# A selective-scan recurrence with its states stored in rows of (state, batch), and B's diagonal made by GpSimd

### Which function is being tuned?

```python
def step(state, inp):                       # state: (B 16, D_INNER 256, D_STATE 16)
    x_t, dt_t, B_t, C_t = inp
    dA = jnp.exp(jnp.clip(dt_t[:, :, None] * A[None], -10.0, 10.0))
    dB = dt_t[:, :, None] * B_t[:, None, :]
    state = jnp.clip(state * dA + x_t[:, :, None] * dB, -10.0, 10.0)
    y_t = jnp.einsum('bdn,bn->bd', state, C_t) + D * x_t
    return (state, y_t)
_, ys = jax.lax.scan(step, state0, (tm(x_in), tm(dt), tm(Bm), tm(Cm)))
```

### What was edited?

The two operands of the feed matmul change places, so that the fed input, and with it the state, lies with (state, batch) in the partitions and (group, channel) in the columns. The decays are still computed with channels in the partitions; TensorE now turns them, four transposes a step, and VectorE reads the turned decays from PSUM. The state needs no turning: it is itself the moving operand (256 columns) of the product with C, whose eight columns are the weights, done for four steps at once into partitions 0, 32, 64 and 96 of one PSUM tile. The result is copied to SBUF, turned back by four transposes for four steps, and copied into `y`. B's diagonal is made by GpSimd. `copy_turned` on ScalarE is gone.

```diff
-        states = st.sb("states", [P, W, HF, L])
-        kept = st.sb("kept", [P, HF, L])
-        moved = st.sb("moved", [P, HF, L])
-        turned_sb = [st.sb(f"turned_sb{i}", [P, HF * GR, P]) for i in range(2)]
-        feed_ps = [st.ps(f"feed_ps{i}", [P, HF, L]) for i in range(4)]
-        turn_ps = [st.ps(f"turn_ps{i}", [P, HF * GR, P]) for i in range(2)]
-        y_ps = [st.ps(f"y_ps{i}", [P, HF, W, NBATCH]) for i in range(2)]
...
-                for hf in range(HF):
-                    for n in range(2):
-                        p = t % 4 + n
+                for g in range(GR):
+                    for p in (t % 4, t % 4 + 1):
                         r = slice(32 * p, 32 * p + 32)
-                        mm = pe.matmul(feed_ps[p][:, hf, :], tok[r, v, hf * P:(hf + 1) * P],
-                                       b_blk[v % 2][r, 2 * h:2 * h + 2, :, :].rearrange("p g n b -> p (g n b)"), start=True, stop=True)
+                        mm = pe.matmul(feed_ps[p][:, g, :], b_blk[v % 2][r, 2 * h + g, :, :].rearrange("p n b -> p (n b)"),
+                                       tok[r, v, 0:D], start=True, stop=True)
                 mm.then_inc(sem("fed"), 1)
 
             def turn(t):
-                pe.wait_ge(sem("stepped"), t + 1)
+
+                if t % W == 0:
+                    pe.wait_ge(sem("expd"), 2 * (t // W) + 2)
                 if t >= 2:
-                    pe.wait_ge(sem("turn_copied"), t - 1)
-                for hf in range(HF):
-                    for g in range(GR):
-                        mm = pe.transpose(turn_ps[t % 2][:, GR * hf + g, :], states[:, t % W, hf, g * P:(g + 1) * P],
-                                          consts["ident"][:, :])
+                    pe.wait_ge(sem("mult_done"), t - 1)
+                for g in range(GR):
+                    for hf in range(HF):
+                        mm = pe.transpose(decay_ps[t % 2][:, g, hf * P:(hf + 1) * P],
+                                          decay[t // W % 2][:, hf, t % W, g * P:(g + 1) * P], consts["ident"][:, :])
                 mm.then_inc(sem("turned"), 1)
 
-            def read(t):
-                pe.wait_ge(sem("turn_copied"), t + 1)
-                if t == 0:
+            def read(q):
+                pe.wait_ge(sem("stepped"), QUAD * (q + 1))
+                if q == 0:
                     pe.wait_ge(sem("c_ready"), 1)
-                if t % W == 0 and t >= 2 * W:
-                    pe.wait_ge(sem("y_copied"), t // W - 1)
-                for hf in range(HF):
-                    for g in range(GR):
-                        mm = pe.matmul(y_ps[t // W % 2][:, hf, t % W, g * B8:(g + 1) * B8], turned_sb[t % 2][:, GR * hf + g, :],
-                                       c_blk[:, g * SEQ + t, :], start=True, stop=True)
+                    pe.wait_ge(sem("y_set"), 1)
+                if q >= 1:
+                    pe.wait_ge(sem("y_copied"), q)
+                for g in range(GR):
+                    for j in range(QUAD):
+                        t = QUAD * q + j
+                        mm = pe.matmul(y_ps[32 * j:32 * j + B8, g, :], c_blk[:, g * SEQ + t, :], states[:, t % W, g, :],
+                                       start=True, stop=True)
                 mm.then_inc(sem("read_out"), 1)
 
+            def turn_back(q):
+                pe.wait_ge(sem("y_copied"), q + 1)
+                if q >= 1:
+                    pe.wait_ge(sem("back_copied"), q)
+                for g in range(GR):
+                    for hf in range(HF):
+                        mm = pe.transpose(back_ps[:, g, hf, :], y_sb[:, g, hf * P:(hf + 1) * P], consts["ident"][:, :])
+                mm.then_inc(sem("y_turned"), 1)
+
+            turn(0)
             feed(0)
-            feed(2)
-            for t in range(SEQ + 2):
-                if 4 <= t + 2 < SEQ and t % 2 == 0:
+            turn(1)
+            for t in range(0, SEQ, 2):
+                if t + 2 < SEQ:
                     feed(t + 2)
-                if 1 <= t <= SEQ:
-                    turn(t - 1)
-                if t >= 2:
-                    read(t - 2)
+                    turn(t + 2)
+                if t % QUAD == 0 and t >= QUAD:
+                    read(t // QUAD - 1)
+                if t % QUAD == 2 and t >= QUAD:
+                    turn_back(t // QUAD - 1)
+                if t + 2 < SEQ:
+                    turn(t + 3)
+            read(NQ - 1)
+            turn_back(NQ - 1)
 
         @block.scalar
         def _(act):
-            act.wait_ge(sem("w_loaded"), 16 * 13)
+            act.wait_ge(sem("w_loaded"), NLOAD)
             act.activation(a_exp[:, :, :], a_log[:, :, :], ACT.Exp).then_inc(sem("a_done"), 1)
             act.wait_ge(sem("a_ready"), 1)
 
             def decays(v, some):
                 if v >= 2 and some.start == 0:
-                    act.wait_ge(sem("mult_done"), W * (v - 1))
+                    act.wait_ge(sem("turned"), W * (v - 1))
                 for n in some:
                     hf, n = n // NS, n % NS
                     out = decay[v % 2][:, hf, :, :].rearrange("p t (g n b) -> p n g b t", g=GR, n=NS)[:, n]
@@ -1565,16 +1586,19 @@
                     if n == NS - 1:
                         e.then_inc(sem("expd"), 1)
 
-            def copy_turned(t):
-                act.wait_ge(sem("turned"), t + 1)
-                if t >= 2:
-                    act.wait_ge(sem("read_out"), t - 1)
-                act.activation(turned_sb[t % 2][:, :, :], turn_ps[t % 2][:, :, :], ACT.Copy).then_inc(sem("turn_copied"), 1)
-
-            def copy_y(v):
-                act.wait_ge(sem("read_out"), W * (v + 1))
-                to = y[:, :, :].rearrange("p h (b t) -> p h t b", t=SEQ)[:, :, v * W:(v + 1) * W, :]
-                act.activation(to, y_ps[v % 2][:, :, :, :], ACT.Copy).then_inc(sem("y_copied"), 1)
+            def copy_y(q):
+                act.wait_ge(sem("read_out"), q + 1)
+                if q >= 1:
+                    act.wait_ge(sem("y_turned"), q)
+                act.activation(y_sb[:, :, :], y_ps[:, :, :], ACT.Copy).then_inc(sem("y_copied"), 1)
+
+            def copy_back(q):
+                act.wait_ge(sem("y_turned"), q + 1)
+                to = y[:, :, :].rearrange("p h (g b t) -> p g h t b", g=GR, b=B8)[:, :, :, QUAD * q:QUAD * (q + 1), :]
+                of = back_ps[:, :, :, :].rearrange("p g h (j x) -> p g h j x", j=QUAD)[:, :, :, :, 0:B8]
+                for g in range(GR):
+                    copied = act.activation(to[:, g], of[:, g], ACT.Copy)
+                copied.then_inc(sem("back_copied"), 1)
 
             decays(0, range(0, 32))
             for v in range(NWIN):
@@ -1582,48 +1606,52 @@
                     t = v * W + tt
                     if v + 1 < NWIN:
                         decays(v + 1, range(4 * tt, 4 * tt + 4))
-                    copy_turned(t)
-                    if tt == 2 and v >= 1:
-                        copy_y(v - 1)
-            copy_y(NWIN - 1)
+                    if t % QUAD == 2 and t >= 6:
+                        copy_y(t // QUAD - 1)
+                    if t % QUAD == 0 and t >= 8:
+                        copy_back(t // QUAD - 2)
+            copy_back(NQ - 2)
+            copy_y(NQ - 1)
+            copy_back(NQ - 1)
+
+        @block.gpsimd
+        def _(pool):
+            pool.wait_ge(sem("w_loaded"), NLOAD)
+            for v in range(NWIN):
+                if v >= 2:
+                    pool.wait_ge(sem("fed"), 4 * (v - 1))
+                of = tok[:, v, D:WIDE].unsqueeze(1).unsqueeze(3).to_broadcast([P, 2 * GR, NS, B8])
+                pool.tensor_tensor(b_blk[v % 2][:, :, :, :], diag_b[:, :, :, :], of, ALU.mult).then_inc(sem("b_ready"), 1)
 
         @block.vector
         def _(dve):
-            dve.wait_ge(sem("w_loaded"), 16 * 13)
-
-            def b_diagonal(v):
-                if v >= 2:
-                    dve.wait_ge(sem("fed"), 4 * (v - 1))
-                of = tok[:, v, HF * P:WIDE].unsqueeze(1).unsqueeze(3).to_broadcast([P, 2 * GR, NS, B8])
-                dve.tensor_tensor(b_blk[v % 2][:, :, :, :], diag_b[:, :, :, :], of, ALU.mult).then_inc(sem("b_ready"), 1)
-
-            b_diagonal(0)
+            dve.wait_ge(sem("w_loaded"), NLOAD)
+
             dve.wait_ge(sem("a_done"), 1)
             dve.tensor_scalar(a_neg[:, :, :], a_exp[:, :, :], -1.0, None, ALU.mult).then_inc(sem("a_ready"), 1)
             dve.memset(states[:, W - 1, :, :], 0.0).then_inc(sem("a_ready"), 1)
+            dve.memset(y_ps[:, :, :], 0.0).then_inc(sem("y_set"), 1)
             c_of = c_in[:, :, :].rearrange("p g t -> p (g t)").unsqueeze(2).to_broadcast([P, GR * SEQ, B8])
             dve.tensor_tensor(c_blk[:, :, :], c_of, diag_c[:, :].unsqueeze(1).to_broadcast([P, GR * SEQ, B8]),
                               ALU.mult).then_inc(sem("c_ready"), 1)
             dve.wait_ge(sem("a_ready"), 2)
             for t in range(SEQ):
                 v, tt = t // W, t % W
-                if tt == 0:
```

(43 more changed lines are left out.)

### What did one profiled run look like?

One profiled execution on the slowest core, in us unless ns is written; L12 is line 12 of the kernel. 1 busy time (PEld: TensorE's weight loads), 2 busy tenths in 40 slices (PEclk: granted clock), 3 DMA queues, 4 the chain that ended last, 5 costly groups with the idle time before them and its releaser, 6 DMA issues. The chain is left out here.

```text
span 5109.9 us, 89796 instructions
## 1 busy us (share of the span) xinstructions
PE 4056.3 (79%) x33676; PEld 2499.5 (49%) x33676; DVE 2293.9 (45%) x4413; ACT 1910.4 (37%) x3553; POOL 859.5 (17%) x868
## 2 busy tenths in 40 slices
PE   5996478589929994999975986499999984996298
PEld 3553345245514442555542433388888862553143
DVE  3664632344443323555642335355555443564332
ACT  2443012223314442433442447355555522443044
POOL 1110057111003442221201320000000001110032
PEclk8997689778959996999986997555555557997599
DMA  2220053121110002222201002400000011220100
GB/s 77 57 60 4 16 154 41 29 67 49 39 31 11 0 0 38 51 40 40 46 7 31 0 3 86 57 1 1 1 1 1 1 52 48 64 58 10 36 0 17
DMA packets 203478, 169.32 MB, mean 33 GB/s; under 512 B 93570, under 2 KB 178180, under 8 KB 198564
## 3 DMA queue, kind: packets, MB, share of 16 engines
q1 hardware_dynamic: 191860, 155.27, 12.3%
q0 software_dynamic: 11264, 8.92, 1.3%
HBM read 106.93 MB, written 52.46 MB: 31 GB/s over the span
## 5 line engine op out<-in xcount | busy, mean ns | idle before, releaser
L1537 PEld LDWEIGHTS ssm_y_ps<-ssm_c_blk,ssm_turned_sb 128*128 128x128 f32 x2048 | 468.3, 334 | 0.0
L601 ACT ACTIVATE att_prob<-att_slot 128x768 f32<-128x768 f32 (+1 forms) x384 | 283.6, 739 | 472.4 <-PE att_slot L494 320.3
L707 DVE TENSOR_REDUCE att_neg<-att_slot 128x6 f32<-128x768 f32 (+1 forms) x384 | 329.7, 861 | 245.2 <-PE att_slot L469 149.6
L1537 PE MATMUL ssm_y_ps<-ssm_c_blk,ssm_turned_sb 128*128 128x8 f32 x2048 | 438.9, 344 | 0.0
L2434 PE MATMUL e_out_ps<-e_hid,e_down_w 128*128 128x512 f32 x784 | 396.3, 595 | 2.0 <-POOL e_hid L2477 2.0
L1179 DVE TENSOR_REDUCE att_neg<-att_slot 128x6 f32<-128x768 f32 x256 | 244.7, 956 | 228.7 <-PE att_slot L975 225.0
L1100 ACT ACTIVATE att_prob<-att_slot 128x768 f32<-128x768 f32 x256 | 207.4, 810 | 330.6 <-PE att_slot L989 330.6
L1572 ACT ACTIVATE ssm_turned_sb<-ssm_turn_ps 128x512 f32<-128x512 f32 x256 | 152.9, 597 | 413.9 <-PE ssm_turn_ps L1525 413.9
L1515 PE MATMUL ssm_feed_ps<-ssm_b_blk,ssm_tok 32*128 32x256 f32 x1024 | 263.9, 670 | 49.3 <-DVE ssm_b_blk L1598 49.0
L2458 ACT ACTIVATE e_weight<-e_wb_ps 128x512 f32<-128x512 f32 x256 | 152.7, 597 | 397.0 <-PE e_wb_ps L2419 376.6
L1525 PE MATMUL ssm_turn_ps<-main_ident,ssm_states 128*128 128x128 f32 x1024 | 282.8, 432 | 9.4 <-DVE ssm_states L1623 9.4
(11 more groups left out here) (441 smaller groups left out, 7850.9 us busy)
## 6 DMA issues: line engine op xcount, KB each, us to landing
stack_rows<-att_parts SPq DMA_DIRECT2D x192, 96.0 KB, 2.3
att_qst<-stack_rows SPq DMA_DIRECT2D x96, 96.0 KB
att_kst<-stack_rows SPq DMA_DIRECT2D x96, 96.0 KB
att_qst<-stack_rows SPq DMA_DIRECT2D x96, 64.0 KB
att_kst<-stack_rows SPq DMA_DIRECT2D x96, 64.0 KB
e_gate_w<-in_m_gate_w SPq DMA_DIRECT2D x6, 1024.0 KB, 4.9
e_down_w<-in_m_down_w SPq DMA_DIRECT2D x6, 1024.0 KB, 9.4
diff_q<-att_parts SPq DMA_DIRECT2D x64, 96.0 KB, 2.1
```

The costliest lines, as they stand in the source:

```text
L601: act.activation(prob[(k // 2) % 2][:, 2 * (k % 2):2 * (k % 2) + 2, :], x[:, :, 0:SW], ACT.Exp, scale=SCALE).then_inc(sem("exped"), 1)
L707: dve.tensor_reduce(neg[:, 2 * k:2 * k + 2, :], x, AX.X, ALU.max, negate=True).then_inc(sem("maxed"), 1)
L1537: mm = pe.matmul(y_ps[t // W % 2][:, hf, t % W, g * B8:(g + 1) * B8], turned_sb[t % 2][:, GR * hf + g, :], c_blk[:, g * SEQ + t, :], start ...
```

### How long did it take before?

| what | before |
|---|---|
| time, median of 3 (range) | 5113.32 us (5103.67 to 5116.76) |
| profiled execution: time, span | 5111.76 us, 5109.9 us |
| busy in the span: PE, PEld, DVE, ACT, POOL | 79%, 49%, 45%, 37%, 17% |
| mean granted TensorE clock, whole span | 0.79 |
| scan: first L1619 to last L1623 starts | 3277.9 us to 4162.0 us |
| scan: PE busy between 3440 and 3600 us | 160.00 of 160.00 us |
| scan: DVE idle ahead of L1614 (two rows) | 147.2 + 151.6 us |
| scan: DVE idle ahead of L1619 | 104.5 us |
| scan: ACT `decay` exponentials L1564, mean | 491 to 492 ns, x1024, starting every 345 ns |
| GpSimd TENSOR_TENSOR, 128x512 f32 (L2477, an expert stage) | 1279 ns |

### What happened to the run time?

The edit saved 7.7% of the run time.

| what | before | after |
|---|---|---|
| time, median (range) | 5115.04 us (5103.67 to 5123.75) | 4722.9 us (4716.07 to 4725.63) |
| ratio after to before, 95% interval | | 0.9233 [0.9211, 0.9254] |
| profiled execution: time, span | 5111.76 us, 5109.9 us | 4725.63 us, 4723.8 us |
| mean granted clock, whole span | 0.790 | 0.862 |
| scan, first to last start of the clip | 883.4 us | 496.6 us |

A forecast was written before the change was run, and what follows sets the result against it. The prediction took TensorE to bound the 884 us scan; afterwards VectorE's 3.82 us for two steps plus 0.15 us a step gives about 530 us, saving 350: 4763 us, range 4720 to 4890.

The forecast's parts named there:

- TensorE bounded the scan before, at half clock: Scan before: TensorE busy 200.00 of 200 us at clock 0.50, two steps taking 7.0 us, the 256 steps 884 us.
- The clock would rise for most of the scan: Scan after: streaming wide matmuls instead of loading weights lifts TensorE's clock from 0.50 towards 1.00; chance 0.65.
- TensorE would need 2.5 us for two steps at the full clock: Scan after: TensorE's need for two steps, 2.5 us at full clock, 5.0 at half, with column groups side by side.
- The column groups of the read run side by side: Read with C: four column groups overlap, adding about 1.0 us for two steps; otherwise TensorE needs about 7.9 or 4.0.
- VectorE then sets the pace: Scan after, once the clock rises: VectorE's three operations set the pace, 3.82 us for two steps.
- 0.15 us a step for handovers and clock changes: Scan after: allowance of 0.15 us a step beyond VectorE's pace, giving a scan of about 530 us.
- GpSimd's multiplication is covered: Scan after: GpSimd's multiplication for B's diagonal, once in eight steps, is hidden behind other work.
- The way to slower: Scan: clock stays 0.50 and column groups run one after another; two steps about 7.9 us, scan 1011, kernel 5240 us.

### Why was the prediction right, and which terms were off?

The prediction forecast a faster kernel, 4763 us with a range of 4720 to 4890; it took 4722.9, ratio 0.9233 [0.9211, 0.9254]. The direction held, and so did the main steps of the mechanism; the time came out at the bottom edge of the range.

- **TensorE bounded the scan before, at half clock.** Right: its records filled 200.00 of 200 us at clock 0.50. What ended this is the operand order of the read, the product of the state with C. The kernel before with only that changed (C's eight columns as weights, the turned state as a 256-column moving operand, the result not brought back into `y`'s layout) took 4769.74 us in one run, 344 less than the 5113.3 of the kernel before beside it; the changed kernel with only that undone took 5115.31, ratio 1.0005 [0.9996, 1.0015]. **The wide read is the main cause of the measured outcome: with it the granted clock in the scan is 1.00, the 2.4 GHz level, and without it 0.50, the 1.2 GHz level, in either layout.** In the new layout the reads also became shorter in themselves: those of four steps take 1.05 us, about 2.1 at half the clock by estimate, where the old ones took 6.8 (two of 1.57 and two of 1.85). How the gain there splits between the clock and this is not shown.
- **The clock would rise for most of the scan.** Given a chance of 0.65; it rose. It was 0.50 up to 3290 us, 5 us into the scan, and 1.00 from 3310 us on, and mean 0.862 over the program. What stood before the rise was the same mix of wide matmuls and turns (four transposes each). The prediction leaned on a dense stretch of an expert stage that had 1.00, but the old scan was as dense at 0.50, so what was known beforehand didn't decide it. The Trainium skill, TensorE: Matmul & The Clock Gate, section "What's actually happening", says that the default state is throttled and that "activity releases the throttle". The wide-read kernels agree with that; the kernel before doesn't on the face of its records, which fill 200.00 of 200 us of the scan at clock 0.50. Here a loaded 128x128 block that met only eight columns went with the half clock. Why it does is not shown by any run.
- **TensorE would need 2.5 us for two steps at the full clock, half of its need at half clock.** Too low, without harm. Its records fill 81.13 of 100 us, about 3.2 us for two steps of 1.947 by estimate. The turns hardly shortened with the clock: 0.59 us, against 0.69 and 0.89 before.
- **The column groups of the read run side by side.** This was the condition under which the prediction had TensorE at 5.0 us for two steps at half clock, and it is right: sixteen passes take 1.05 us when the results of the four steps go to four groups of 32 partitions, and 3.62 us when all go to one. That is also stated by the Trainium skill, TensorEngine Tiling (Array Packing), section "Key Properties": tiles operate independently. With all reads sent to one group the scan took 545.0 us against 496.6, so this is worth 48 us even at the full clock.
- **VectorE then sets the pace.** Right: it is busy 94.71 of 100 us, ScalarE 74.81, and a step starts every 1.91 us. VectorE's waits for other engines fell from 384 to 8.5 us.
- **0.15 us a step for handovers and clock changes: the term that was mis-sized.** It put the scan at 530 us and the saving at 350. The scan took 496.6 us, 1.947 a step by 255 steps, so the term is 0.04 us, and nearly all of that is not a handover: clips stretched by GpSimd's product take 8.3 us in all (mean 459 against 426 ns), 0.033 a step. TensorE runs two steps ahead with the decays and the fed input, and VectorE's waits for it after the first clip are 1.7 us. I should have added nothing to the 1.91 us of the undisturbed rows, which hold VectorE's own short gaps already.
- **GpSimd's multiplication is covered.** Only in part. It delays no one by its length, but the clip that runs beside it takes 0.69 to 0.70 us in 29 of 30 cases and 0.84 in one, in place of 0.43. With the product put back on VectorE the scan took 6.6 us more; the kernel's time, 4728.78 against 4722.9 us, doesn't separate the two beyond the intervals.
- **The way to slower** needed the clock to stay at 0.50 and the column groups to run in turn. Neither happened.

The new layout with its column groups is the smaller part of the gain. In the old layout with the wide read the scan took 547.3 us, 50.7 more than after. In it VectorE waited 46.8 us for ScalarE's decays. ScalarE's copies of the turned states may be behind that, but TensorE was also nearly full, 97.30 of 100 us. The new layout without those copies, but with all reads sent to one column group, took 545.0 us at 98.11 of 100: doing without the copies gained next to nothing as long as TensorE was full.

### What carries over to other kernels?

Where a matmul loads a full block of weights to meet a few columns, exchange the operands: even where the estimated passes cost the same at the present clock, as here, streaming many columns under small weights went with twice the clock, which took the stage's feed matmuls from 2.01 to 1.06 us, though its turns only from 0.69 and 0.89 to 0.59. Put small results into different column groups of PSUM, so that they run side by side (1.05 us in place of 3.62 here); a layout in which several steps' operands stand ready at once makes that possible. Then read off the next engine's undisturbed period, since a stage whose other engines run ahead can come very near it: 1.947 us a step against 1.91 here.

### What did the runs show of the hardware?

- TensorE's records can fill a stretch (200.00 of 200 us) at the granted clock 0.50 for a whole stage of 884 us, and with one group of matmuls changed in form the same stage runs at 1.00.
- VectorE's clip from SBUF to SBUF on 128x512 float32 (426 ns, where its operations with two inputs take 683 to 692) is stretched by a product on GpSimd to 700, once to 845 ns, while the two operations with a PSUM operand kept 686 to 693 ns all through. The Trainium skill, Advanced Engine Details and Errata, section "Mode Summary", says that the second SBUF port of VectorE is shared with GpSimd, and that an operation in the two-port mode interferes with it. This trace agrees for the clip: 0.70 us beside the product, 0.43 without.
- Four column groups ran side by side: sixteen passes of 256 float32 columns took 1.05 us into four groups and 3.62 us into one, both at clock 1.00.
- With the granted clock at 1.00 in place of 0.50, a feed of eight passes went from 2.01 to 1.06 us, four transposes only from 0.69 and 0.89 to 0.59 (old layout, the wide read alone).
- GpSimd's product itself took a mean of 1077 ns here, against 1279 ns for one of the same shape in an expert stage.
- An independent operation between two dependent ones on VectorE cost 0.48 us where its own length was 0.68.
